# Sixteen heads between two expert layers: the first head's second half squared by row on VectorE, its values split by halves, its transposes ahead of two projections, and smaller moves at both ends and at both feed-forward starts

## The chip, the cores and the metric

One Trainium2 chip, one core. The metric is the device time of one launch in microseconds (us). Of the kernel before there are three timed runs and one profiled execution, which is an execution of its own with a time of its own.

## The reference, cut to what matters

```python
x = L0_attn_x                                   # (1, 1024, 256)
x = x + 0.5 * ffn(_layernorm(x), gate_w, gate_b, w1, w2, w3, sw1, sw2, sw3)
x = x + attn(_layernorm(x), Wq, Wk, Wv, Wproj, q_rms_w, k_rms_w, subln_w)
x = x + 0.5 * ffn(_layernorm(x), gate_w, gate_b, w1, w2, w3, sw1, sw2, sw3)

def attn(x, ...):                               # 16 heads of width 128
    q = rmsnorm(x @ Wq, q_rms_w); k = rmsnorm(x @ Wk, k_rms_w); v = x @ Wv
    scores = q @ k.T / sqrt(128) - slope[head] * distance, causal
    y = rmsnorm(softmax(scores) @ v, subln_w)
    return y @ Wproj

def ffn(x, ...):                                # 8 experts of width 176 and a shared one
    scores = sqrt(softplus(x @ gate_w.T)); the best 2 of (scores + gate_b) give cw
    return sum_e (cw[:, e] * silu(x @ w1[e].T) * (x @ w3[e].T)) @ w2[e].T + shared(x)
```

## The kernel before

All 1024 tokens stay in SBUF as eight blocks of 128 (`x`, index `tb`; `TB = 8`, `HB = 4` blocks to a half). Every engine runs its own hand-written program, and they meet only at semaphores, so an instruction that waits holds up whatever stands behind it on its engine. Products that need more than one pass of precision use a high and a low part (`xT_hi` and `xT_lo`, `v_hi` and `v_lo`, and so on): ScalarE (ACT) copies a result out of PSUM as the high part, VectorE (DVE) or GpSimd (POOL) subtracts it to get the low part, and TensorE (PE) multiplies hi by hi, hi by lo and lo by hi.

The program has three stretches.

1. **First feed-forward, `ffn(0)`.** A half of the normalised `x` is written as `xn`, transposed by `transpose_stream(m)`, evicted by `stream_hi(m)` (ACT) and `stream_lo(m)` (DVE). `m` counts the halves: 0 and 1 feed `ffn(0)`, 2 and 3 the heads, 4 and 5 `ffn(1)`. Each half has two chunks of 128 channels (`c`). `logits(half)` multiplies the transposed half by the gate weights, a chain of some twenty small instructions on DVE and ACT chooses experts from it, and `up` and `back` do the large products.
2. **Sixteen heads, `run_heads`.** `body(i)` works on head `i` in eight steps `t`: `transpose_p`, `score(i, t + 2)`, two blocks of the next head's projection (`project_qkv(n, 2t)` and `(n, 2t + 1)`, with `n = i + 1`, for `t < 4`) and `values`. On ACT the same step evicts projections (`qkv_row`), takes the exponential (`exp`) and copies transposed weights (`pt_hi`). On DVE it adds the bias and takes the row minimum (`bias_and_min`) and makes `pt_lo`. Query and key rows are scaled by their RMS: POOL squares them (`square_qk`), DVE sums (`qk_sum`), ACT takes the root (`qk_rsqrt`), POOL multiplies (`scale_qk`), and PE transposes the scaled rows (`transpose_half`). For head 0 alone the second half of this comes just in front of and inside `body(0)`, and both of its transposes stand in step 1 (`half_steps(0) == (1, 1)`).
3. **Second feed-forward, `ffn(1)`,** like the first, then the output. `stay_busy` issues products of the identity with no reader.

The waits that matter at the change are these. `score(0, 3)` waits until `bias_and_min(0, 2)` has emptied the score banks. `score(0, 4)` waits for the low part of the second-half queries, made from the transposes of step 1. `qkv_row(1, 0)` on ACT waits for `v_lo` of head 0. `logits(half)` waits for both `xT_lo` chunks of its half. The last wait on SyncE (SP) is for the two output transfers.

## Time and profile before

| | us |
|---|---|
| three timed runs | 699.30, 701.22, 702.67 (median 701.22) |
| profiled execution, its own time | 699.54 |
| its span, first to last instruction | 697.7 |
| PE busy | 666.0 (95%) |
| DVE busy | 510.3 (73%) |
| ACT busy | 464.1 (67%) |
| POOL busy | 307.0 (44%) |

The span and the engines' busy times are of the profiled execution. Its own time is 1.84 us longer than its span, which is what lies around the first and the last instruction. The mean granted clock of TensorE over the span is 0.998 of full speed. A busy share is a mean over the whole span. A stretch of it in which an engine waits for another one can only be seen in a window.

### The profile page before, as it was taken

The numbers are of one execution on the slowest core, as the hardware profiler recorded it, in microseconds if no ns is written. First come the engines' busy times: TensorE is split into PE (matmuls) and PEld (weight loads), VectorE is DVE, ScalarE is ACT, GpSimd is POOL, SyncE is SP. The second block draws the span as 40 slices with busy tenths as digits, with TensorE's granted clock in tenths as the row PEclk, the third lists the DMA queues.
The fourth block names the chain that finished last, engine by engine and source line by source line (L and its number), as shares of the span: only waits on it lengthen the run. The fifth ranks groups of instructions, "written<-read, shape, count | busy, mean of one in ns | idle before, by whom it ended". The sixth has DMA issues, their size and how long they took to land.

```text
span 697.7 us, 13813 instructions
## 1 busy us (share of the span) xinstructions
PE 666.0 (95%) x4550; PEld 623.2 (89%) x4550; DVE 510.3 (73%) x1207; ACT 464.1 (67%) x1024; POOL 307.0 (44%) x193
## 2 busy tenths in 40 slices
PE   3999997899999999999999999999999998979997
PEld 2788887899999999999999999999999997958886
DVE  5756654668796877878687787868778788766654
ACT  6455756778677777868777786867778676554442
POOL 4176625535354353545345444534544430204662
PEclk9999999999999999999999999999999999999999
DMA  6292000001000000000000010000000001007500
GB/s 202 95 241 81 1 1 24 0 24 31 9 24 8 24 8 23 30 8 23 8 23 8 23 30 8 23 8 23 8 0 8 8 1 48 1 1 186 149 30 31
DMA packets 18321, 25.81 MB, mean 37 GB/s; under 512 B 2704, under 2 KB 10096, under 8 KB 18288
## 3 DMA queue, kind: packets, MB, share of 16 engines
q1 hardware_dynamic: 18288, 25.38, 12.9%
q8 instruction: 19, 0.31, 0.2%
q14 instruction: 14, 0.11, 0.1%
HBM read 24.26 MB, written 1.11 MB: 36 GB/s over the span
## 4 chain that ended last, share of the span: by engine, by line
PE 81%; DVE 8%; ACT 5%; issue 3%; POOL 2%; DMA 1%; DVEq 0%; SPq 0%; POOLq 0%; ACTq 0%
PE ps L1182 19%; PE ps L1315 14%; PE ps L1282 13%; PE ps L1206 9%; PE ps L1290 8%; PE ps L1365 6%; PE ps L1238 5%; PE ps L1341 4%; POOL ff_h L500 1%; DVE pT_lo L945 1%; DVE pT_lo L1006 1%; ACT srow L687 1%; PE ps L1192 1%; DMA qT_hi<-cw_dram 1%; ACT kT L629 1%
## 5 line engine op out<-in xcount | busy, mean ns | idle before, releaser
L1006 DVE TENSOR_TENSOR pT_lo<-ps,pT_hi 128x512 fp32r<-128x512 f32 (+1 forms) x192 | 101.7, 552 | 68.3 <-ACT pT_hi L694 68.3
L485 POOL TENSOR_TENSOR sq<-qkv 128x1024 f32<-128x1024 f32 x32 | 60.6, 1894 | 149.1 <-ACT qkv L593 149.1
L593 ACT ACTIVATE qkv<-ps 128x384 f32<-128x384 f32 x128 | 62.5, 488 | 87.5 <-PE ps L1182 85.2
L1282 PE MATMUL ps<-kT,qT_hi 128*128 128x512 f32 (+3 forms) x384 | 108.8, 364 | 6.6 <-DVE neg_max L995 3.4
L687 ACT ACTIVATE srow<-srow,neg_max 128x128 f32<-128x128 f32 (+7 forms) x128 | 99.2, 775 | 21.6 <-DVE neg_max L995 20.9
L995 DVE CUSTOM_DVE_ANT_0 srow<-ps,alibi 128x128 f32<-128x128 f32 (+7 forms) x128 | 96.3, 753 | 6.3 <-issue 6.3
L491 POOL TENSOR_TENSOR qkv<-qkv,qk_r 128x1024 f32<-128x1024 f32 x32 | 60.7, 1898 | 77.1 <-ACT qk_r L708 77.1
L694 ACT ACTIVATE pT_hi<-ps 128x512 fp32r<-128x512 f32 (+1 forms) x192 | 86.1, 483 | 8.1 <-PE ps L1290 7.5
L1315 PE MATMUL ps<-pT_lo,v_hi 128*128 128x256 f32 x320 | 90.0, 281 | 0.0
L1315 PE MATMUL ps<-pT_hi,v_hi 128*128 128x256 f32 x320 | 89.9, 281 | 0.0
L1315 PE MATMUL ps<-pT_hi,v_lo 128*128 128x256 f32 x320 | 89.9, 281 | 0.0
L1290 PE MATMUL ps<-ident,srow 128*128 128x128 f32 x576 | 85.6, 276 | 1.1 <-ACT srow L687 0.7
L1182 PE MATMUL ps<-w_hi,xT_hi 128*128 128x384 f32 x240 | 82.4, 344 | 0.8 <-DVE xT_lo L855 0.8
L1182 PE MATMUL ps<-w_lo,xT_hi 128*128 128x384 f32 x240 | 80.8, 337 | 0.0
L1182 PE MATMUL ps<-w_hi,xT_lo 128*128 128x384 f32 x240 | 80.8, 337 | 0.0
L1282 PEld LDWEIGHTS ps<-kT,qT_hi 128*128 128x128 f32 x384 | 63.0, 191 | 12.9 <-DVE neg_max L995 4.3
L1290 PEld LDWEIGHTS ps<-ident,srow 128*128 128x128 f32 x576 | 67.1, 142 | 3.4 <-ACT srow L687 0.9
L1282 PE MATMUL ps<-kT,qT_lo 128*128 128x128 f32 (+2 forms) x192 | 65.7, 342 | 0.0
L869 DVE TENSOR_TENSOR srow<-ps,ff_s 128x512 f32<-128x512 f32 x52 | 35.5, 690 | 40.7 <-ACT ff_s L603 28.5
L1315 PEld LDWEIGHTS ps<-pT_lo,v_hi 128*128 128x128 f32 x320 | 61.0, 191 | 0.0
L1315 PEld LDWEIGHTS ps<-pT_hi,v_hi 128*128 128x128 f32 x320 | 61.0, 191 | 0.0
L1315 PEld LDWEIGHTS ps<-pT_hi,v_lo 128*128 128x128 f32 x320 | 60.9, 190 | 0.0
(179 smaller groups left out, 1719.6 us busy)
## 6 DMA issues: line engine op xcount, KB each, us to landing
raw<-w_qkv SPq DMA_DIRECT2D x16, 384.0 KB, 3.0
raw<-w_proj SPq DMA_DIRECT2D x16, 128.0 KB, 2.1
qT_hi<-cw_dram SPq DMA_DIRECT2D x8, 256.0 KB, 6.6
qT_lo<-cw_dram SPq DMA_DIRECT2D x8, 224.0 KB, 5.2
raw<-w_down SPq DMA_DIRECT2D x2, 768.0 KB, 6.6
x<-x_in SPq DMA_DIRECT2D x2, 512.0 KB, 4.1
qT_lo<-cw_dram SPq DMA_DIRECT2D x8, 128.0 KB, 5.3
qT_lo<-cw_dram SPq DMA_DIRECT2D x4, 256.0 KB, 5.4
```

The lines of the kernel that those rows point to most:

```text
L485: pool.tensor_tensor(sq[:, :, :], qk, qk, ALU.mult).then_inc(s_sq, 1)
L491: pool.tensor_tensor(qk, qk, r, ALU.mult).then_inc(s_qkn, 1)
L593: act.activation(qkv[:, tb, :], ps[:, M_BANK + tb % 2, 0:3 * D], ACT.Copy).then_inc(s_row, 1)
L687: act.activation(row, row, ACT.Exp, bias=neg_max[:, par, t:t + 1], scale=-1.0, accum_out=row_sum[:, par, t:t + 1]).then_inc(s_exp, 1)
L694: act.activation(pair_part(pT_hi, t, b0, nb), chunk_bank(t, c, nb), ACT.Copy).then_inc(s_pthi, 1)
L995: dve.tensor_tensor_reduce(out=srow[:, P * ROW_AT[t]:P * ROW_AT[t] + k], in0=scores[:, score_at(t):score_at(t) + k], in1=alibi[:, par, T - ...
L1006: dve.tensor_tensor(pair_part(pT_lo, t, b0, nb), chunk_bank(t, c, nb), pair_part(pT_hi, t, b0, nb).bitcast(F32), ALU.subtract).then_inc(s_ ...
L1182: last = pe.matmul(ps[:, M_BANK + tb % 2, 0:3 * D], a[:, c, tb * P:(tb + 1) * P], b[:, c, :], start=m == 0, stop=m == last_of)
L1206: last = pe.matmul(ps[:, bank, :], weights[:, c, jt * P:(jt + 1) * P], part[:, c, half * HT:(half + 1) * HT], start=n == 0, stop=n == 3)
L1282: last = pe.matmul(out_, a[:, par, q], b[:, par, k], start=n == 0, stop=n == 2)
L1290: last = pe.transpose(ps[:, PT_BANK + (FIRST[t] + c) % 2, b * P:(b + 1) * P], srow[:, (ROW_AT[t] + b0 + b) * P:(ROW_AT[t] + b0 + b + 1) * ...
L1315: last = pe.matmul(out_, a[:, par, s, :], b[:, PAIR_AT[u] + s, first:], start=s == 0 and m == 0, stop=s == blocks - 1 and m == 2, skip_gro ...
```

## The change

Nothing that is computed changes. What changes is on which engine some work runs and in what order.

* **Head 0, second half.** POOL's `square_qk(0, 1)` and DVE's `qk_sum(0, 1)` go. In their place DVE takes each block as its row is evicted (`first_row_squares(tb)`): two instructions with an accumulator for each block, eight in all. `values_hi(0)` and POOL's split of the values become two halves each, the first half of each ahead of the second half's rows.
* **Head 0, step 0 and 1.** `bias_and_min(0, 2)` moves ahead of `pt_lo(0, 0)` on DVE. The two transposes of step 1 move ahead of both projections of that step on PE, and their evictions on ACT ahead of the two `qkv_row`.
* **First projection of the second half.** `project_qkv(0, 4)` does its four `xT_hi` products first, with a wait for each chunk.
* **`logits`.** The two `xT_hi` products first, waits by chunk. In `ffn(1)` the first `up_a` product moves ahead of `transpose_stream(5)` and the first `up_b` product ahead of `logits(1)`. DVE makes both chunks of `stream_lo(4)` ahead of `normalise(5)`. `stay_busy` ahead of it has 5 products where it had 10.
* **Start.** ACT normalises one block, then takes the second half's `norm_factors(1)`, then the other three blocks. DVE's `prepare_small` stands ahead of `normalise(1)`.
* **End.** The second output transfer of 512 KB becomes two of 256 KB, the first of them after the first of the last two additions.

```diff
@@ sync @@
-            for half in range(2):
-                sp.wait_ge(s_acc, 2 * 3 + 2 * half)
-                sp.dma_start(out[half * HT:(half + 1) * HT, :]...
+            for added, first, end in ((2, 0, HB), (3, HB, HB + 2), (4, HB + 2, TB)):
+                sp.wait_ge(s_acc, 4 + added)
+                sp.dma_start(out[first * P:end * P, :]...
@@ gpsimd @@
-            square_qk(0, 1)
-            pool.wait_ge(s_vhi, 1)
-            pool.tensor_tensor(v_lo[:, 0, :, :], qkv[:, :, 2 * D:3 * D], v_hi[:, 0, :, :].bitcast(F32), ALU.subtract)\
-                .then_inc(s_vlo, 1)
+            for half in range(2):
+                pool.wait_ge(s_vhi, half + 1)
+                blocks = half_blocks(half)
+                last = pool.tensor_tensor(v_lo[:, 0, blocks, :], qkv[:, blocks, 2 * D:3 * D],
+                                          v_hi[:, 0, blocks, :].bitcast(F32), ALU.subtract)
+            last.then_inc(s_vlo, 1)
             scale_qk(0, 1)
@@ scalar @@
-            normalise(0)
+            normalise(0, (0,))
             norm_factors(1)
+            normalise(0, range(1, HB))
...
+                    if t == half_steps(i)[0] == half_steps(i)[1]:
+                        second_half(i, par, 0)
+                        second_half(i, par, 1)
                     if nxt and t < HB:
                         qkv_row(n, 2 * t)
...
             stream_hi(3)
+            first_values_hi(0)
             exp(0, 0, 0)
             for tb in range(HB, TB):
                 qkv_row(0, tb)
                 if tb == HB:
                     exp(0, 0, 1)
-            values_hi(0, 0)
+            first_values_hi(1)
             qk_rsqrt(0, 1)
@@ vector @@
+            prepare_small()
             normalise(1)
-            prepare_small()
...
+            def first_row_squares(tb):
+                dve.wait_ge(s_row, tb + 1)
+                for a in range(2):
+                    at = 2 * (tb - HB) + a
+                    part = qkv[:, tb, a * D:(a + 1) * D]
+                    last = dve.tensor_tensor_reduce(out=sq[:, tb - HB, a * D:(a + 1) * D], in0=part, in1=part, scale=1.0,
+                                                    scalar=0.0, op0=ALU.mult, op1=ALU.add,
+                                                    accum_out=qk_ss[:, 1, at:at + 1])
+                if tb == TB - 1:
+                    last.then_inc(s_qkss, 1)
...
+                    if leading(i, t):
+                        bias_and_min(i, par, t + 2)
                     if att and t < 7:
                         pt_lo(i, t)
...
-            qk_sum(0, 1)
+            for tb in range(HB, TB):
+                first_row_squares(tb)
...
-            stream_lo(4, (0,))
+            stream_lo(4)
             normalise(5)
-            stream_lo(4, (1,))
             stream_lo(5)
@@ tensor @@
+                terms = [(c, a, b) for c in range(CC) for a, b in ((xT_hi, whi), (xT_hi, wlo), (xT_lo, whi))]
+                if first:
+                    terms = [term for part in (xT_hi, xT_lo) for term in terms if term[1] is part]
...
-                    transpose_stream(5)
-                    product(A_BANKS[0], up_a, units[0][2], 0).then_inc(s_a, 1)
+                    product(A_BANKS[0], up_a, units[0][2], 0).then_inc(s_a, 1)
+                    transpose_stream(5)
+                    product(B_BANKS[0], up_b, units[0][2], 0).then_inc(s_b, 1)
                 logits(1)
-                if f == 1:
-                    product(B_BANKS[0], up_b, units[0][2], 0).then_inc(s_b, 1)
...
-            stay_busy(10, 2)
+            stay_busy(5, 2)
```

How the orders change at the three places that matter is read from the instruction lists of the two programs. First PE in `body(0)`, step 1, before. The rows are the transposes of weights (`ident,srow`), `score(0, 3)` (`kT,qT`), the end of `project_qkv(1, 3)` and, last, the transposes of the scaled keys and queries (`ident,qkv`). Eight rows of the two projections stand in between.

```order
L1290 MATMUL ps<-ident,srow 128x128 x2
L1282 MATMUL ps<-kT,qT_hi 128x512 x2
L1282 MATMUL ps<-kT,qT_lo 128x512
L1182 MATMUL ps<-kT,xT_hi 128x384 x2
L1182 MATMUL ps<-kT,xT_lo 128x384
...
L1341 MATMUL ps<-ident,qkv 128x128 x8
L1290 MATMUL ps<-ident,srow 128x128 x3
```

The same place on PE after the change.

```order
L1319 MATMUL ps<-ident,srow 128x128 x2
L1311 MATMUL ps<-kT,qT_hi 128x512 x2
L1311 MATMUL ps<-kT,qT_lo 128x512
L1370 MATMUL ps<-ident,qkv 128x128 x8
L1212 MATMUL ps<-kT,xT_hi 128x384 x2
L1212 MATMUL ps<-kT,xT_lo 128x384
```

The eight transposes have moved from behind the two projections to the place right behind `score(0, 3)`.

Second, DVE between the second bias row of head 0 and `pt_lo(0, 1)`, before. `L814` is `qk_sum(0, 1)`, `L1006` is `pt_lo`, `L995` is `bias_and_min`.

```order
L1122 COPY regroup<-fold_ident 128x128
L814 TENSOR_REDUCE qk_ss<-sq 128x8
L1006 TENSOR_TENSOR pT_lo<-ps,pT_hi 128x128
L993 MEMSET carrier 128x1
L995 ISA srow,neg_max<-ps,alibi 128x384
L995 ISA neg_max 128x1
```

The same stretch of DVE after the change. The squares stand there as eight pairs of `L1014` rows, of which one pair is shown.

```order
L1148 COPY regroup<-fold_ident 128x128
L1014 ISA sq,qk_ss<-qkv 128x128
L1014 ISA qk_ss 128x1
...
L1002 MEMSET carrier 128x1
L1004 ISA srow,neg_max<-ps,alibi 128x384
L1004 ISA neg_max 128x1
L1027 TENSOR_TENSOR pT_lo<-ps,pT_hi 128x128
```

The one reduction has become eight pairs, and the bias row of block 2 now stands ahead of `pt_lo(0, 0)`.

Third, PE at the start of `ffn(1)`, before. `gw` are the gate's logits, `ident,srow` is `transpose_stream(5)`, `up_a` and `up_b` are the first two large products.

```order
L1153 MATMUL ps<-ident 128x128 x10
L1192 MATMUL ps<-xT_hi,gw 128x512
L1192 MATMUL ps<-xT_lo,gw 128x512
...
L1159 MATMUL ps<-ident,srow 128x128 x8
L1206 MATMUL ps<-xT_hi,up_a 128x512
...
L1192 MATMUL ps<-xT_hi,gw 128x512
...
L1206 MATMUL ps<-xT_hi,up_b 128x512
```

The same place on PE after the change.

```order
L1179 MATMUL ps<-ident 128x128 x5
L1222 MATMUL ps<-xT_hi,gw 128x512 x2
L1222 MATMUL ps<-xT_lo,gw 128x512 x2
L1236 MATMUL ps<-xT_hi,up_a 128x512
...
L1185 MATMUL ps<-ident,srow 128x128 x8
L1236 MATMUL ps<-xT_hi,up_b 128x512
...
L1222 MATMUL ps<-xT_hi,gw 128x512 x2
L1222 MATMUL ps<-xT_lo,gw 128x512 x2
```

The first large product of each kind now stands around the transposes, and the second logits behind both.

## Rows read from the trace of the kernel before

**Rows 1.** The page's chain that ended last, by engine.

```profile
PE 81%; DVE 8%; ACT 5%; issue 3%; POOL 2%; DMA 1%; DVEq 0%; SPq 0%; POOLq 0%; ACTq 0%
```

**Rows 2.** Busy time by stretch: stretch, length, engines, granted clock, DMA share, GB/s.

```profile
112.00:125.00 13.00, 9.14 (x56) 8.46 (x55) 5.79 (x16) 7.05 (x17) 7.95 (x4) 1.00 0.01 3
150.00:181.00 31.00, 31.00 (x228) 30.08 (x227) 24.63 (x61) 23.22 (x55) 14.39 (x8) 1.00 0.06 18
629.00:693.00 64.00, 64.00 (x377) 56.06 (x375) 36.67 (x52) 28.10 (x47) 34.20 (x22) 1.00 0.38 100
```

**Rows 3.** PE in order of time, head 0: start, busy, what, [idle before, releaser].

```profile
107.00 0.46 PE L1182 MATMUL ps<-w_hi,xT_hi 128*128 128x384 f32 x1 [0.80 <-DVE xT_lo L855]
...
117.22 0.73 PE L1282 MATMUL ps<-kT,qT_hi 128*128 128x512 f32 x2 [2.39 <-DVE neg_max L995]
...
118.02 0.51 PE L1182 MATMUL ps<-kT,xT_hi 128*128 128x384 f32 x2
...
120.11 1.03 PE L1341 MATMUL ps<-ident,qkv 128*128 128x128 f32 x8
...
122.93 0.62 PE L1282 MATMUL ps<-kT,qT_hi 128*128 128x384 f32 x2 [1.46 <-DVE qT_lo L1011]
```

**Rows 4.** ACT, POOL and DVE in order of time, the same stretch.

```profile
111.89 0.49 ACT L593 ACTIVATE qkv<-ps 128x384 f32<-128x384 f32 x1 [0.55 <-PE ps L1182]
...
112.46 1.90 POOL L485 TENSOR_TENSOR sq<-qkv 128x1024 f32<-128x1024 f32 x1 [5.83 <-ACT qkv L593]
...
114.31 2.35 POOL L537 TENSOR_TENSOR v_lo<-qkv,v_hi 128x1024 fp32r<-128x1024 f32 x1
114.39 1.22 DVE L814 TENSOR_REDUCE qk_ss<-sq 128x8 f32<-128x1024 f32 x1 [4.66 <-POOL sq L485]
...
115.64 0.30 ACT L705 ACTIVATE qk_ln<-qk_ss,epst 128x8 f32<-128x8 f32 x1 [2.17 <-DVE qk_ss L814]
...
116.60 0.55 DVE L995 CUSTOM_DVE_ANT_0 srow<-ps,alibi 128x384 f32<-128x384 f32 x1
116.62 1.90 POOL L491 TENSOR_TENSOR qkv<-qkv,qk_r 128x1024 f32<-128x1024 f32 x1
```

**Rows 5.** Nearest rows for the new pieces, from the timeline and POOL's groups.

```profile
105.02 1.09 ACT L586 ACTIVATE xT_hi<-ps 128x512 fp32r<-128x512 f32 x2 [0.28 <-PE ps L1159]
106.87 0.28 DVE L995 CUSTOM_DVE_ANT_0 srow<-ps,alibi 128x128 f32<-128x128 f32 x1
107.08 0.08 DVE L995 DVE_READ_ACCUMULATOR2_ANT neg_max<- 128x1 f32 x1
L519 POOL TENSOR_TENSOR wp_lo<-raw,wp_hi 128x256 fp32r<-128x256 f32 x15 | 11.1, 739 | 6.1 <-ACT wp_hi L721 6.1
```

**Rows 6.** The start, in order of time.

```profile
7.74 2.07 ACT L578 ACTIVATE ysq<-x,shift,rstd 128x256 f32<-128x256 f32 x4
...
10.27 1.38 DVE L847 TENSOR_SCALAR srow<-x,mv,rstd 128x256 f32<-128x256 f32 x4 [2.09 <-ACT rstd L564]
...
11.95 1.22 DVE L823 TENSOR_TENSOR gw<-gw 128x16 fp32r<-128x16 f32 x1
```

**Rows 7.** The start of the second feed-forward, in order of time.

```profile
610.29 1.38 DVE L847 TENSOR_SCALAR srow<-x,mv,rstd 128x256 f32<-128x256 f32 x4
611.59 0.68 DVE L855 TENSOR_TENSOR xT_lo<-ps,xT_hi 128x512 fp32r<-128x512 f32 x1
...
613.42 1.04 PE L1159 MATMUL ps<-ident,srow 128*128 128x128 f32 x8
...
616.15 0.47 PE L1192 MATMUL ps<-xT_hi,gw 128*128 128x512 f32 x1 [0.78 <-DVE xT_lo L855]
```

**Rows 8.** The end, and the page's landing times of two sizes.

```profile
694.39 0.39 SPq L436 DMA_DIRECT2D out<-x  x1
raw<-w_proj SPq DMA_DIRECT2D x16, 128.0 KB, 2.1
out<-x SPq DMA_DIRECT2D x2, 512.0 KB, 3.0
```

More of the change, by code:

```diff
@@ L737, in values_hi, with first_values_hi @@
                 act.activation(v_hi[:, par, :, :], qkv[:, :, 2 * D:3 * D], ACT.Copy).then_inc(s_vhi, 1)
+            def first_values_hi(half):
+                act.wait_ge(s_row, HB * (half + 1))
+                blocks = half_blocks(half)
+                act.activation(v_hi[:, 0, blocks, :], qkv[:, blocks, 2 * D:3 * D], ACT.Copy).then_inc(s_vhi, 1)
             def body(i, it, par):
@@ L849, in normalise, with stream_lo @@
                 last.then_inc(s_xn, 1)
-            def stream_lo(m, columns=range(CC)):
-                for c in columns:
+            def stream_lo(m):
+                for c in range(CC):
                     dve.wait_ge(s_xThi, CC * m + c + 1)
@@ L1089, in body @@
                         y_lo(i, 0)
-                    if att and t < TB - 2:
+                    if att and t < TB - 2 and not leading(i, t):
                         bias_and_min(i, par, t + 2)
@@ L1178, in project_qkv @@
                 whi, wlo = weights_of(n)
[L1179 to L1184 removed]
+                terms = [(c, a, b) for c in range(CC) for a, b in ((xT_hi, whi), (xT_hi, wlo), (xT_lo, whi))]
+                if first:
+                    terms = [term for part in (xT_hi, xT_lo) for term in terms if term[1] is part]
+                for m, (c, a, b) in enumerate(terms):
+                    if first:
+                        pe.wait_ge(s_xThi if a is xT_hi else s_xTlo, CC * 3 + c + 1)
+                    last = pe.matmul(ps[:, M_BANK + tb % 2, 0:3 * D], a[:, c, tb * P:(tb + 1) * P], b[:, c, :],
+                                     start=m == 0, stop=m == last_of)
                 last.then_inc(s_qkv, 1)
@@ L1189, in logits @@
                     pe.wait_ge(s_gw, 2)
-                    pe.wait_ge(s_xTlo, CC * (4 * f + half + 1))
-                    for n, (c, part) in enumerate((c, part) for c in range(CC) for part in (xT_hi, xT_lo)):
-                        last = pe.matmul(ps[:, G_BANK + half, :], gw2[:, c, :], part[:, c, half_columns(half)],
-                                         start=n == 0, stop=n == 3)
+                    for part, ready in ((xT_hi, s_xThi), (xT_lo, s_xTlo)):
+                        for c in range(CC):
+                            pe.wait_ge(ready, CC * (4 * f + half) + c + 1)
+                            last = pe.matmul(ps[:, G_BANK + half, :], gw2[:, c, :], part[:, c, half_columns(half)],
+                                             start=part is xT_hi and c == 0, stop=part is xT_lo and c == CC - 1)
                     last.then_inc(s_lgT, 1)
```

34 lines of the change are left out of this document (14 added, 20 removed).

## The prediction, as it was put on record

> **What bounds the kernel now.** I read the chain that ended last first: PE has 81% of it [rows 1]. Then the busy time by stretch: in 150:181 and in 629:693 PE is busy for the whole of the window, and granted the full clock, 2.4 GHz [rows 2]. The heads and the second feed-forward are thus PE's, and none of their products is taken away, so a microsecond won ahead of them is won for the whole span, and one won on another engine inside them is worth nothing. In 112:125 PE is busy for 9.14 of 13 us [rows 2]. PE's own rows name the idle time there: 0.80 us before the first projection of the second half, 2.39 us before `score(0, 3)`, 1.46 us before `score(0, 4)` [rows 3], together 4.65 us. The last view is the order of time on the other engines at these waits, at the start, at the start of `ffn(1)` and at the end [rows 4, 6 to 8].
>
> **First projection.** PE waits until 107.00 for the second chunk of `xT_lo` [rows 3]. The four `xT_hi` products need only ACT's two evictions, which end at 105.02 + 1.09 = 106.11 [rows 5]. They go ahead in the 0.80 us that PE was idle, and the two `xT_lo` products end the block. The wait shrinks to perhaps 0.1 us: gain 0.7, bounds 0.4 and 0.8. The rows of blocks 4 to 7 leave PE and ACT by this much earlier, the last at 112.38 - 0.75 = 111.6 [rows 4].
>
> **The scale factors of the second half.** Before: last row out at 112.38, squares on POOL 1.90, sum on DVE 1.22, root on ACT from 115.64, scaling on POOL not before 116.62, because the value split (2.35) stands there first; scaled rows at 118.52 [rows 4]. After: DVE squares block by block. No row shows this instruction with two inputs in SBUF; the nearest is the 128x128 bias row with its accumulator read, 0.28 us, the read beginning 0.21 us after it and taking 0.08 [rows 5]. A pair thus costs between 0.21 and 0.36 us. Eight pairs are 1.7 to 2.9 us, but six are hidden, since the rows come about a microsecond apart and DVE has 4.66 us idle there [rows 4]. Only the last block's two pairs are on the path, 0.4 to 0.7 us: sums at 112.2. ACT has by then copied the second half of the values, about half of the 1.09 us that two 128x512 evictions took [rows 5], and the two small instructions of the root end 0.55 us later, at 112.8. POOL's half split costs between 0.74 us (256 wide, [rows 5]) and 2.35 us (1024 wide, [rows 4]); I take 1.3, by the width. It starts when ACT has copied the values, 112.2, and ends at 113.5. The first half was done before, in the 5.83 us that POOL sat idle [rows 4]. Scaling, 1.90, ends at 115.4 instead of 118.5.
>
> **Step 1 of head 0.** `bias_and_min(0, 2)` no longer waits behind `pt_lo(0, 0)`, which waited for ACT, which waited for the root. It starts after the squares at 112.2 and ends near 112.9. PE reaches `score(0, 3)` at 117.22 - 2.39 - 0.75 = 114.1, so the 2.39 us go. The score takes 0.80 (117.22 to 118.02, [rows 3]): 114.9. Now the moved transposes stand first, and what is behind them on PE, both projections, waits for POOL until 115.4: a new wait of 0.5 us. Then transposes, 0.9 us as far as PE is held, both projections, 2.09 us (118.02 to 120.11, [rows 3]), and three short transposes, 0.4: 118.9. `score(0, 4)` needs the evicted and split queries. Before, these were ready 122.93 - (120.11 + 1.03) = 1.8 us after the transposes; now at 116.4 + 1.8 = 118.2, behind the projections. So PE starts `score(0, 4)` at about 118.9 instead of 122.93, **4.0 us earlier**; I take 3.9 with the first projection in it. Lower bound: a half split of 2.35 and squares of 0.7 move the scaling to 116.8, and 2.6 are left. Upper bound: 4.65, no new wait. On ACT the two `qkv_row` of step 1 stand behind the moved evictions, but their projections come later too, so they wait for PE, not for the queue.
>
> **The start of `ffn(1)`.** The two chunks of `xT_lo` in front delay `normalise(5)` by one subtraction: it starts 0.6 us after 610.29 and ends at 612.3, not 611.67. But `transpose_stream(5)` had not begun then: it stood behind `logits(0)` until 613.42 [rows 7]. `logits(0)` and the first large product now end at about 612.3, and the transposes follow at once: 1.1 us earlier, and so do their evictions. The second logits began at 616.15 with all four products; now the two `xT_hi` products are done before the last chunk of `xT_lo` is there, which takes another 0.7 us off. The experts' chain that hangs on them, and with it the first full stretch of PE, moves by **1.8 us**. Bounds 0.9 (only the transposes gain, and the product in front of the logits is in the way) and 2.3 (the four products wholly hidden). Five `stay_busy` products fewer cost nothing if the clock stays.
>
> **The start.** ACT's first block alone and then the root lets `normalise(1)` start before 10.27, where DVE waited 2.09 us for it; the other three of the four blocks, 2.07/4 each, come out 0.5 us later [rows 6]. DVE's small preparation, with an instruction of 16 columns that took 1.22 us beside POOL's cast, is out of the way before the cast begins. Gain at the second logits: some 0.5. The transposes of the first half and the cast of `up_a` behind them lose the same 0.5. Bounds -0.5 and +1.4 (the whole of `normalise(1)`); I take 0.3.
>
> **The end.** The last transfer is issued at 694.39 as before, with 256 KB. 128 KB landed in 2.1 us, 512 KB in 3.0 [rows 8]; by size 2.5. The piece in front starts 0.6 us earlier. Gain 0.4, bounds 0 and 0.6.
>
> **Sum.** 3.9 + 1.8 + 0.3 + 0.4 = 6.4 us, bounds 3.0 and 8.9, which will not all fall together. The profiled execution took 699.54 (1.84 more than its span), so it would become 693.1. The timed runs lie higher, median 701.22. The mean of all four executions is 700.7, and from there I predict 694.3.
>
> **A rule weighed.** One row speaks of two engines in each other's way: the 16-column subtraction on DVE took 1.22 us and ended when the first of POOL's two casts did [rows 6]. The Trainium skill (SBUF — State Buffer, "SBUF: two separate sides") says that a DVE instruction with two inputs in SBUF and a GpSimd instruction that reads SBUF exclude each other for the whole instruction, the one that started first going first. By that rule, the trace agrees in this row, and the squares, which have two such inputs, could be held up by POOL's split of the values.
>
> **Rivals.**
>
> *The squares meet the value split.* POOL's second half split may start while the last block's squares are still due, and DVE then stands for the rest of it, up to 1.3 us, as the 16-column row stood for 1.22. For it: both become ready within 0.1 us of each other, at 112.2. Against it: DVE's pairs start 0.5 us sooner than POOL can, and a start of DVE's in front holds only POOL, by at most 0.4. If it happens, root, scaling and `score(0, 4)` slip by about 1.2: gain 5.2, time 695.5. Chance 0.15.
>
> *The head seam gives its gain back.* After `score(0, 4)` a queue that did not move as much as PE becomes the new wait. ACT's `pt_hi(0, 2)` moves by only some 2.5 us by my schedule, and if what follows it runs on ACT's time, 2.5 of the 3.9 are left and the whole is 5.0. If the heads swallow all of it, 2.5 are left: time 698.2, no change by the bound. Against it: ACT is busy for 7.05 of 13 us there [rows 2] and waits for PE. Chance 0.08.
>
> *The change does not do what it says at `ffn(1)`.* If the chain there is set by ACT's table loads and evictions and not by the logits' inputs, 1.8 become about 0: time 696.1. The waits named are for `xT_lo` [rows 7], which speaks against it. Chance 0.08.
>
> *Slower.* The clock falls at the start of `ffn(1)`, because five products that filled a wait are gone. At 1.2 GHz every product takes twice its time. It decides from 6.4 us of PE work at half clock on; with the ten or so us of work between there and 629 at the low clock the time is 698 to 702, and if it lasts into 629:693, where PE is busy for 64 of 64 us [rows 2], above 705. Against it: after the 2.39 us of idle time in head 0 the granted clock of 112:125 is still 1.00 [rows 2, 3], and the shortened filling leaves no idle time as long. The Trainium skill (TensorE: Matmul & The Clock Gate, "What's actually happening") holds that the throttled state is the default and that activity releases it. Chance 0.03.
>
> **How the numbers follow.** The forecast has 0.66, the rivals 0.34. A gain of over 0.5% (3.5 us; about what a measurement of this kernel tells from no change) is met by the forecast, by the lock and by most of the other two faster rivals: 0.87. Within 0.5%: 0.10. Slower: 0.03. The range reaches from a gain of 8 us on the lower base (699.5 - 8 = 691.5) to one of about 3.2 us on the higher (701.2 - 3.2 = 698.0).
>
> **What would show it.** In the changed profile: the wait before `score(0, 3)` gone; a wait of about 0.5 us on POOL before the eight transposes; `score(0, 4)` near 118.7; pairs of squares of 0.2 to 0.36 us; second logits near 614.4; the span's windows of the heads as full as before. Wrong would be: scaled rows later than 117, a PE wait on DVE in steps 2 to 4 of head 0 that was not there, a granted clock below 1.00 after 610.

## The result, and the profile after

| | before | after |
|---|---|---|
| timed executions, median (us) | 701.06 (four, 699.30 to 702.67) | 692.38 (four, 692.03 to 692.63) |
| profiled execution, its own time | 699.54 | 692.63 |
| its span | 697.7 | 690.6 |
| PE busy in the span | 666.0 | 665.6 |

The ratio of after to before is 0.9863, with an interval of 0.9828 to 0.9898. The medians are 8.7 us apart and the profiled executions 6.9. The forecast was a gain of 6.4, to 694.3. The changed kernel was therefore faster than the forecast, and the pair of profiles shows less of the gain than the medians. On the later chips, where before was executed 87 times, its median was 702.67 (698.74 to 708.43), and that of the changed kernel, 15 executions with those above, 692.31 (691.20 to 693.17).

First PE in order of time around the head seam of the changed kernel, in the columns of [rows 3].

```profile
105.77 0.39 PE L1212 MATMUL ps<-w_hi,xT_hi 128*128 128x384 f32 x1
106.53 0.65 PE L1212 MATMUL ps<-w_hi,xT_lo 128*128 128x384 f32 x2
...
113.42 0.71 PE L1311 MATMUL ps<-kT,qT_hi 128*128 128x512 f32 x2
...
115.17 1.09 PE L1370 MATMUL ps<-ident,qkv 128*128 128x128 f32 x8 [0.80 <-POOL qkv L491]
...
118.44 0.60 PE L1311 MATMUL ps<-kT,qT_hi 128*128 128x384 f32 x2
```

Of the three waits of [rows 3] (0.80, 2.39 and 1.46 us) none is left. `score(0, 3)` starts at 113.42 and `score(0, 4)` at 118.44, where it was 122.93. One new wait stands in their place, 0.80 us on POOL ahead of the eight transposes. The producers answer to [rows 4, 5]:

```profile
111.26 0.63 ACT L745 ACTIVATE v_hi<-qkv 128x512 fp32r<-128x512 f32 x1
111.26 0.29 DVE L1014 CUSTOM_DVE_ANT_0 sq<-qkv 128x128 f32<-128x128 f32 x1 [0.53 <-ACT qkv L595]
111.48 0.08 DVE L1014 DVE_READ_ACCUMULATOR2_ANT qk_ss<- 128x1 f32 x1
111.70 0.55 DVE L1004 CUSTOM_DVE_ANT_0 srow<-ps,alibi 128x384 f32<-128x384 f32 x1
111.81 0.30 ACT L708 ACTIVATE qk_ln<-qk_ss,epst 128x8 f32<-128x8 f32 x1
111.97 1.29 POOL L538 TENSOR_TENSOR v_lo<-qkv,v_hi 128x512 fp32r<-128x512 f32 x1 [4.24 <-ACT v_hi L745]
113.22 1.90 POOL L491 TENSOR_TENSOR qkv<-qkv,qk_r 128x1024 f32<-128x1024 f32 x1
```

One half of the last block is squared in 0.29 us, both halves by 111.77. POOL starts its half split at 111.97, after DVE's squares, and takes 1.29. The scaling ends at 115.12, where before it ended at 118.52.

Busy time by stretch, in the columns of [rows 2]. The heads and the second feed-forward are as full as before.

```profile
107.00:121.00 14.00, 13.20 (x83) 12.61 (x83) 7.53 (x36) 9.40 (x25) 5.77 (x4) 1.00 0.09 30
145.00:176.00 31.00, 31.00 (x228) 30.07 (x226) 24.62 (x63) 23.00 (x54) 14.39 (x8) 1.00 0.06 18
622.00:686.00 64.00, 64.00 (x378) 56.16 (x376) 36.80 (x52) 28.13 (x48) 34.19 (x22) 1.00 0.35 100
```

The page's chain is still PE's: 82% where [rows 1] has 81%.

```profile
PE 82%; DVE 7%; ACT 4%; issue 3%; POOL 2%; DMA 1%; DVEq 0%; SPq 0%; POOLq 0%; ACTq 0%
```

The start of `ffn(1)`, which answers to [rows 7], and the end, which answers to [rows 8].

```profile
606.25 1.38 DVE L856 TENSOR_SCALAR srow<-x,mv,rstd 128x256 f32<-128x256 f32 x4
607.68 1.09 PE L1185 MATMUL ps<-ident,srow 128*128 128x128 f32 x8
609.54 0.63 PE L1222 MATMUL ps<-xT_hi,gw 128*128 128x512 f32 x2
610.01 0.84 PE L1222 MATMUL ps<-xT_lo,gw 128*128 128x512 f32 x2
...
686.90 0.97 SPq L436 DMA_DIRECT2D out<-x  x2
```

The transposes start at 607.68 where they started at 613.42. PE's waits ahead of the first and of the second logits are gone. What the seam is worth is read at PE's wait on the experts, before and after:

```profile
625.83 0.50 PE L1206 MATMUL ps<-xT_hi,up_a 128*128 128x512 f32 x1 [1.20 <-ACT ff_s L603]
618.95 0.50 PE L1236 MATMUL ps<-xT_hi,up_a 128*128 128x512 f32 x1 [1.11 <-ACT ff_s L605]
```

So the profiles, read by themselves, give this: 0.27 us at the start (PE's first wait on the experts ends at 24.70, not 24.98), 4.22 more by `score(0, 4)`, nothing in the heads, 2.4 more by the first full stretch of `ffn(1)` (6.88 between the two rows, less 4.49), 0.2 at the end. That is 7.1, the difference of the spans. It does not explain 8.7, and still less the 10 of the later chips.

The mean granted clock of the profiled execution of before is 0.998 and that of the changed kernel 1.00. The difference costs nothing, because it lies behind PE's last product. Windows of before, PE alone (busy, granted clock, DMA share, GB/s):

```profile
13.00:693.00 680.00, 662.96 (x4538) 1.00 0.12 32
694.00:696.00 2.00, 0.00 (x0) 0.91 0.34 115
696.00:697.70 1.70, 0.00 (x0) 0.50 0.52 174
```

### The profile page after: what moved, and what is told of

It reads as the page before. It is cut to its first block, busy times and chain, and to the rows that moved or that the text cites. A ratio compares the mean times of both kernels' runs of the same rounds, so it can differ in the third digit from the quotient of the medians.

```text
span 690.6 us, 13803 instructions
## 1 busy us (share of the span) xinstructions
PE 665.6 (96%) x4540; PEld 622.6 (90%) x4540; DVE 510.2 (74%) x1222; ACT 464.0 (67%) x1025; POOL 305.3 (44%) x193
## 3 DMA queue, kind: packets, MB, share of 16 engines
HBM read 24.26 MB, written 1.11 MB: 37 GB/s over the span
## 4 chain that ended last, share of the span: by engine, by line
PE 82%; DVE 7%; ACT 4%; issue 3%; POOL 2%; DMA 1%; DVEq 0%; SPq 0%; POOLq 0%; ACTq 0%
PE ps L1212 19%; PE ps L1344 14%; PE ps L1311 14%; PE ps L1236 10%; PE ps L1319 8%; PE ps L1394 6%; PE ps L1268 5%; PE ps L1370 4%; POOL ff_h L500 1%; DVE pT_lo L954 1%; DVE pT_lo L1027 1%; PE ps L1185 1%; DMA qT_hi<-cw_dram 1%; ACT srow L690 1%; ACT kT L631 1%
## 5 line engine op out<-in xcount | busy, mean ns | idle before, releaser
L485 POOL TENSOR_TENSOR sq<-qkv 128x1024 f32<-128x1024 f32 x31 | 58.7, 1894 | 144.8 <-ACT qkv L595 144.8
```

The lines of the kernel that those rows point to most:

```text
L485: pool.tensor_tensor(sq[:, :, :], qk, qk, ALU.mult).then_inc(s_sq, 1)
```

## The experiments

Theory 1, formed after the result: the seams give what the profiles show, and the rest is time that the kernel before loses in some executions and not in others. A rival throughout: the rest is the chip's own spread, and the gain is that of the profiles. In the expectations below, "Theory A" is at first the collision at the start and later (from `no_ffn1` on) the clock falling behind idle time of PE, which `fill_head` calls "Theory C"; "Rival B" is the chip's spread.

**One part alone.** `head_only` is the changed kernel with its edits at `logits`, at `ffn(1)`, at the start and at the end undone; `ffn1_only` is the kernel before with those of `logits` and `ffn(1)`.

> The kernel before with only the changes around head 0 (row squares, halved values, leading bias row, transposes ahead, xT_hi products first). By the profiles (the second feed-forward's start, the end and the start undone) the span should be 4.2 us under that of before: 693.5 by span, about 695.4 by its own time. Theory 1, all of the gain is what the profiled executions show (7.1 us by span): timed median 4.2 us under before. Theory 2, executions of before sometimes lose more at the idle PE of head 0 than the profiled one shows, which would be why its four runs spread over 3.4 us and the changed kernel's over 0.6: this kernel's runs stay within 1 us of each other and its median lies 5 to 6 us under before.

> The kernel before with only the changes to the logits and the start of the second feed-forward. By the profiles the span should be 2.4 us under that of before: 695.3 by span, 697.2 by its own time. Theory 1: timed median 2.4 us under before, spread like before's or like the changed kernel's at random. Theory 2 (the idle PE of head 0 makes the spread): this kernel keeps a spread of some 3 us.

Measured: `head_only` 696.73 (695.12 to 699.75, six executions), ratio 0.9911 (0.9881 to 0.9941). `ffn1_only` 699.00 (697.53 to 701.83, nine), ratio 0.9939 (0.9911 to 0.9967). Before, on the same chip, had 702.88. Neither expectation held: both parts gain more than the profiles say (6.2 and 3.9 us, where 4.2 and 2.4 were expected), and `head_only` did not stay within 1 us but spread over 4.6, its slowest at a granted clock of 1.00. What shows why is in the profiled execution of `ffn1_only`. Its span was 700.0, 2.3 longer than that of before, at a granted clock of 1.00, though its seam at `ffn(1)` was 2 us shorter. The start in order of time, DVE, POOL and the first logits of PE:

```profile
10.31 2.66 DVE L852 TENSOR_SCALAR srow<-x,mv,rstd 128x256 f32<-128x256 f32 x4 [2.09 <-ACT rstd L564]
11.31 3.02 POOL L462 CAST up_b<-alibi 128x1584 fp32r<-128x1584 bf16 x2 [8.51 <-DMA alibi<-w_up_b]
12.88 1.47 DVE L824 CAST gw<-gw 128x16 fp32r<-128x16 f32 x1
...
14.28 2.96 POOL L464 CAST pT_hi<-raw 128x3328 fp32r<-128x3328 bf16 x1
14.57 2.69 DVE L828 TENSOR_TENSOR gw<-gw 128x16 fp32r<-128x16 f32 x1
...
17.31 1.22 PE L1217 MATMUL ps<-xT_hi,gw 128*128 128x512 f32 x2 [2.33 <-DVE gw L828]
```

POOL's casts began at 11.31, when `w_up_b` had landed. The four blocks of `normalise(1)` were then not through; they ended at 12.97, in the middle of the pair of casts. The 16-column cast ended at 14.35 with that pair, the 16-column subtraction at 17.26 with the third cast, and PE's first logits had waited for it. In the profile of before, POOL began at 11.64:

```profile
11.57 0.17 DVE L819 CAST gw<-gw 128x16 fp32r<-128x16 f32 x1
11.64 2.95 POOL L462 CAST up_b<-alibi 128x1584 fp32r<-128x1584 bf16 x2 [8.84 <-DMA alibi<-w_up_b]
```

There DVE's 1.38 [rows 6] was through within 0.01 us and the 0.17 had begun, and only one instruction was held. A third of a microsecond in a landing goes with 4.1 us: PE's first wait on the experts ends at 29.08 in `ffn1_only`, at 24.98 in before. Of these, 2.8 are there when the first logits begin (17.31, not 14.52). The other 1.3 are PE's own: from the first logits to the first large product take 4.80 us where they took 3.48, with longer rows behind the 2.33 us of idle time. The changed kernel's DVE is through with all of it long before:

```profile
8.47 0.11 DVE L832 TENSOR_TENSOR gw<-gw 128x16 fp32r<-128x16 f32 x1
8.82 1.38 DVE L856 TENSOR_SCALAR srow<-x,mv,rstd 128x256 f32<-128x256 f32 x4 [0.24 <-ACT rstd L566]
...
11.33 2.95 POOL L462 CAST up_b<-alibi 128x1584 fp32r<-128x1584 bf16 x2 [8.53 <-DMA alibi<-w_up_b]
```

**One step of the head seam undone.** `no_row_squares` has POOL square the second half again, `transposes_behind` has the eight transposes behind both projections.

> The changed kernel with the squares of head 0's second half on POOL again (ahead of the second value half) and the sum on DVE. If the row squares are the core of the head gain: scaled rows 1.8 us later (near 116.9 in the trace's time), score(0,4) 1.8 us later than 118.44, span about 692.4. If the other moves carry it: score(0,4) within 0.5 us of 118.44.

> The changed kernel with the two transposes of step 1 behind both projections again, on PE and ACT. By the prediction's sum the projections would then fill the wait on POOL, but the low part of the queries is ready 1.8 us after the transposes: score(0,4) near 119.2 instead of 118.44, span 0.7 us up at 691.3. If moving the transposes is the main thing: more than 2 us.

Measured, one execution each: 693.91, and 694.82. Without the squares on DVE, PE waits in two places, 1.36 and 1.10 us, and `score(0, 4)` is at 120.28, 1.84 us later:

```profile
114.95 0.73 PE L1312 MATMUL ps<-kT,qT_hi 128*128 128x512 f32 x2 [1.36 <-DVE neg_max L1006]
117.01 1.09 PE L1371 MATMUL ps<-ident,qkv 128*128 128x128 f32 x8 [1.10 <-POOL qkv L491]
```

The 1.84 are the 1.8 that were expected. With the transposes behind, `score(0, 4)` is 1.03 us later (119.47, expected near 119.2), and then the granted clock was 0.50, the lower of its two levels (1.2 GHz), from 121 to 124: the span was 693.0 where 691.3 was expected. That was the second thing that the first pair of profiles did not show.

**The start, both ways.** `no_start` is the changed kernel with the old order at the start. `start_only` is the kernel before with the new one:

```diff
-            normalise(0)
+            normalise(0, (0,))
             norm_factors(1)
+            normalise(0, range(1, HB))
...
+            prepare_small()
             normalise(1)
-            prepare_small()
```

> The changed kernel with the old order at the start (all four blocks of ACT's first half together, DVE's normalise(1) ahead of its small preparation). Theory A (the spread of the kernel before comes in good part from the start, where POOL's cast of w_up_b meets normalise(1) on DVE in some executions and not in others): executions from 692.5 to about 697, median near 694.5, that is 2 us behind the changed kernel; where PE's first stretch begins about 4 us late, the profile shows rows of L852 with 2.6 us in place of 1.4. Rival B (the start is worth what the one profile of before showed, 0.3 us, and the spread is the chip's): median 692.7, the executions within 1 us as those of the changed kernel.

> The kernel before with the new order at the start alone. Theory A: the slowest executions of before (704 and more) disappear, the fastest stay near 698.9; median 700, about 2 us ahead of before on the same chip. Rival B: 0.3 us ahead of before, with the same spread.

> The changed kernel itself, run again beside the others for its own spread. Both theories: median 692.4 within 0.5, all executions within 1 us of each other. Its DVE rows of the start end before POOL's cast begins near 11.3, so nothing there can collide.

Measured: `no_start` 693.91 (691.38 to 697.66), `after_again` 691.86 (691.20 to 693.17), on one chip. The fastest execution of `no_start` is as fast as those of the changed kernel, the two slowest (697.40 and 697.66) lose 5.5 and 5.8 to its median, and the profiled one has DVE's long rows, and long ones on PE until 26.8:

```profile
10.42 2.57 DVE L855 TENSOR_SCALAR srow<-x,mv,rstd 128x256 f32<-128x256 f32 x4 [2.10 <-ACT rstd L566]
24.31 0.63 PE L1235 MATMUL ps<-xT_hi,up_b 128*128 128x512 f32 x1
...
27.07 0.39 PE L1235 MATMUL ps<-xT_lo,up_a 128*128 128x512 f32 x1
```

The same product is 0.63 us long in `fill_head` at a granted clock of 0.50 and 0.39 at 1.00 (from 634 to 638). So PE's first products here ran at the low level, though the view of the granted clock has 1.00 from 20 to 26 and for the whole execution. The collision costs twice: DVE's rows, and the low clock that PE's first products then have for longer. A mean granted clock does not contain this second part.

`start_only` had 701.07 (698.77 to 702.62), before 703.34 (700.06 to 706.78) there: ratio 0.9965 (0.9943 to 0.9988). Its fastest is no faster than before's fastest of all chips, 698.74, but it has none of the slow ones.

**The collision alone taken away.** `cast_waits` moves nothing on DVE or ACT. POOL waits until DVE is done:

```diff
+            pool.wait_ge(s_gw, 2)
             pool.wait_ge(s_in_b, 16)
             for c in range(CC):
                 pool.tensor_copy(up_b[:, c, 0:J], stage_b[:, c, :]).then_inc(s_cast_b, 1)
```

> The kernel before, where POOL's first cast waits until DVE has finished normalise(1) and its small preparation; no instruction of DVE or ACT is moved. Theory (cast and DVE's instructions on SBUF shut each other out; where the cast comes first, four rows of 1.4 us become 2.6): DVE's normalise row 1.38, the subtraction of 16 columns 0.11 and not 1.2, in every execution; the slowest executions (705 and more) are gone; median 1.5 to 2 us ahead of before. Rival (the long rows come from the arriving data, not from POOL): spread and median as before, the long rows appear though the cast has not begun.

```profile
10.43 1.38 DVE L848 TENSOR_SCALAR srow<-x,mv,rstd 128x256 f32<-128x256 f32 x4 [2.09 <-ACT rstd L565]
12.11 0.11 DVE L824 TENSOR_TENSOR gw<-gw 128x16 fp32r<-128x16 f32 x1
...
12.29 2.96 POOL L463 CAST up_b<-alibi 128x1584 fp32r<-128x1584 bf16 x2 [9.48 <-DVE gw L824]
```

Measured: 700.92 (698.82 to 702.42), before there 702.16, ratio 0.9971 (0.9950 to 0.9991). The gain of the median, 1.2, is under the 1.5 to 2 that I expected. The distribution is as expected: none of the 24 executions of `cast_waits` and `start_only` is above 702.65, while 44 of the 87 of before are (9 of 22 beside `cast_waits`). With the long rows and the slowest executions gone by POOL's wait alone, the collision is shown to be the cause of the slow start.

**Exclusion at the head seam.** `lock` holds POOL's first half split until row 4 is out, so that it meets DVE's squares.

```diff
             for half in range(2):
                 pool.wait_ge(s_vhi, half + 1)
+                if half == 0:
+                    pool.wait_ge(s_row, HB + 1)
```

> The changed kernel with POOL's split of the first half of the values held until row 4 is evicted, so that it runs beside DVE's squares of blocks 4 to 6. Theory of the exclusion: the two never overlap in the trace: the first square of block 4 starts at once and POOL's row begins behind it, or POOL is first and the squares wait or show about 1.3 us in place of 0.29; the later blocks catch up, and score(0,4) stays within 0.1 us. Rival (no exclusion): 0.29 for every square and 1.29 for the split, overlapping.

```profile
108.09 1.29 POOL L540 TENSOR_TENSOR v_lo<-qkv,v_hi 128x512 fp32r<-128x512 f32 x1 [1.55 <-ACT qkv L597]
...
108.11 0.38 DVE L1147 TENSOR_REDUCE fold_ident<-ident 128x32 f32<-128x128 f32 x1
108.53 0.95 DVE L1150 COPY regroup<-fold_ident 128x128 f32<-128x128 f32 x1
109.39 0.28 DVE L1016 CUSTOM_DVE_ANT_0 sq<-qkv 128x128 f32<-128x128 f32 x1
```

POOL came first. DVE's copy, 0.23 elsewhere, took 0.95, and the first square began at 109.39, 0.01 after POOL's end. The sum in front of the copy ran beside POOL at its usual 0.38. The blocks behind caught up, and the execution took 692.21. The rival "the squares meet the value split" describes a mechanism that is there. It didn't happen in the changed kernel, because DVE's last squares began at 111.26 and POOL's input came only at 111.89.

**The granted clock.** The profile of `start_only` shows where the clock falls in it. Windows, PE alone (busy, granted clock, DMA share, GB/s):

```profile
116.00:117.00 1.00, 0.00 (x0) 0.98 0.00 0
117.00:118.00 1.00, 0.61 (x2) 0.50 0.00 0
118.00:119.00 1.00, 1.00 (x4) 0.50 0.03 8
119.00:120.00 1.00, 1.00 (x5) 0.50 0.00 0
120.00:121.00 1.00, 1.00 (x6) 0.81 0.00 0
```

PE had idled for 2.40 us ahead of `score(0, 3)`, which starts at 117.39: the clock falls inside that wait. It does so in the profiles of `cast_waits` (116.8; `score(0, 3)` at 116.96) and `start_and_ffn1` (115.9; 116.40) too. So in none of the three had the wait ahead of `score(0, 4)` come yet. In the profile of `fill_head` it fell at 633 to 637 instead, behind the waits of `ffn(1)`. `fill_head` is the kernel before with small products of the identity in the two long waits; `fill_all` has the new start too, and such products ahead of both logits of `ffn(1)`.

```diff
+                        if isinstance(i, int) and i == 0 and t == 1:
+                            stay_busy(8, X_BANK[0])
+                        if isinstance(i, int) and i == 0 and t == 2:
+                            pe.wait_ge(s_ttr, 4)
+                            stay_busy(5, 0)
                         score(i, par, t + 2)
```

> The kernel before with small products put into PE's two long waits of head 0 (8 ahead of score(0,3), 5 ahead of score(0,4), behind the wait for its bias), so that PE isn't idle there for over 1.5 us. Theory C (the idle time at the head seam lets the granted clock fall in some executions, as in the run with the transposes behind, where 121 to 124 had 0.50): granted clock of the span 0.998 or more in every execution, the median about 1 us ahead of before; what spread is left is that of the start. Rival B: same median and spread as before, or slower by the products.

> The kernel before with the new order at the start, and PE's idle time filled with small products at both seams: 9 and 5 in head 0, 5 more ahead of the first logits of ffn(1), 3 ahead of the second. Nothing useful is sooner than in the start-only kernel. Theory (the spread that the start does not explain is the granted clock falling behind PE's idle time, at the head seam in one execution, at the start of ffn(1) in another): the granted clock of every execution is 0.998 or more, all within 1 us of one another, median 699.2, that is 2 us ahead of the start-only kernel and 4 ahead of before. Rival (the dips come at random, or from something other than idle time): clocks of 0.993 to 0.996 are still there, median 700.5 to 701.

Measured: `fill_head` 702.03 (699.05 to 706.50), mean granted clock 0.9963, ratio 0.9979 (0.9957 to 1.0002). `fill_all` 699.65 (698.86 to 702.34), 0.9977, ratio 0.9965 (0.9941 to 0.9990); 4 of its 12 executions still had 0.996 or less, and in its profile the clock fell at 628, behind two waits on the experts (1.19 and 0.73 us) that the changed kernel has too (1.11 and 0.73). `cast_waits` has a second fall there, at 629. The expectation of 0.998 in every execution failed in both. `fill_head` is 1.3 us ahead of before, with an interval that includes none, and `fill_all` 1.4 ahead of `start_only`, where 2 were expected.

**The two seams apart, on one chip.** `no_ffn1` is the changed kernel without the edits of `logits`, `ffn(1)`, `stream_lo` and `stay_busy`; `start_and_ffn1` is the kernel before with those and with the start.

> The changed kernel without all its edits of logits, feed-forward start, xT_lo order and stay_busy. By the traces the seam of ffn(1) is worth 2.3 us: 694.2 at full clock. Theory A (the clock falls behind idle time of PE at either seam, independently): some executions have one dip (0.998 or 0.996) that the changed kernel has not, mean clock 0.998, median 694.9. Rival (dips belong to the head seam alone): clocks as in the changed kernel, median 694.2.

> The kernel before with the edits at the start and at ffn(1), but none at the head seam. At full clock 698.8 less 2.3: 696.5. Theory A: about half of the start-only kernel's clock loss stays (mean clock 0.998), median 697.5. Rival (dips belong to the head seam alone): mean clock 0.996 as in the start-only kernel, median 698.7.

> The changed kernel once more, so that the other three have it on the same chip: median 691.5 to 692.4, mean granted clock 0.999.

Measured: `changed_beside` 692.38 (691.62 to 692.94), `no_ffn1` 695.37 (694.67 to 696.53), `start_and_ffn1` 698.14 (697.78 to 700.49, ratio 0.9942, 0.9920 to 0.9964). The `ffn(1)` and `logits` edits are worth 3.0 us. By the profiles 2.4 of it lie at `ffn(1)` (the wait of PE on the experts moves from 621.80 to 618.71, the heads' end by 0.72, and 3.09 less 0.72 is 2.37). The rest lies ahead, 0.5 of it at PE's first wait on the experts (24.77 and 24.26). The order of the logits in `ffn(0)`, which I had not sized, may be worth something there, but it isn't shown: the same wait ends at 24.70 and 25.14 in the other two profiles of the changed kernel, and at 24.67 in `head_only`, which has the old order.

The clocks settle more than the medians. One fall while PE works, as from 117 to 120 in `start_only`, takes 0.0024 off the mean of an execution. The stretch behind PE's last product takes up to 0.0020 off it in the profiles and costs nothing. So 0.998 can be either, and 0.996 or less is more than that last stretch alone. An execution with a mean granted clock of 0.996 or less was seen in 82 of 156 executions of kernels with the old head seam (before 46 of 87, `start_and_ffn1` 10 of 12, `start_only` and `cast_waits` 7 of 12 each, `fill_head` 5 of 12, `fill_all` 4 of 12, `ffn1_only` 3 of 9), and in 2 of 60 of those with the new one, `no_ffn1` among them (0 of 6). In the profiles a fall while PE works is in 5 of 7 with the old head seam and in 1 of 13 with the new one. `head_only` and `no_ffn1` have the old `ffn(1)` and none at 0.996 or less (0 of 12), `start_and_ffn1` has the new one and 10 of 12. So most of the loss hangs on the head seam. Single falls at `ffn(1)` in the changed kernel are not excluded.

**Which part of the seam.** `behind_timed` is `transposes_behind` again, with its 1.8 us of idle time of PE ahead of `score(0, 4)`; `behind_filled` fills it with 7 small products.

> The changed kernel with the eight transposes behind both projections again, the kernel of the one look before, now timed. At full clock 1.0 us behind the changed kernel: 693.3. Theory A (PE's idle time in front of score(0,4), 1.86 us, lets the granted clock fall behind it): nearly every execution has one or two dips, mean clock 0.997, median 694.7. Rival (the dip of that look was chance): mean clock 0.999 as in the changed kernel, median 693.5.

> The same kernel with 7 small products of the identity put into that idle time, behind the wait for the bias; score(0,4) is not sooner. Theory A with any product of PE as a cure: mean clock 0.999, median 693.3, over a microsecond ahead of the kernel without them. Theory A2 (small products do not count as the large ones do): the dips stay, mean clock 0.997 and median 694.7 as without them. Rival (chance): both kernels 693.3.

Measured: 693.82 (692.84 to 694.56), clock 0.9997, and 693.47 (693.10 to 694.08), clock 0.9993. The expectation of Theory A (nearly every execution with a fall, clock 0.997, median 694.7) failed, and filling the wait made no difference that these runs tell from none. The fall seen in `transposes_behind` did not return in six executions, at least none to 0.996, though the wait was there:

```profile
120.16 0.62 PE L1311 MATMUL ps<-kT,qT_hi 128*128 128x384 f32 x2 [1.81 <-DVE qT_lo L1032]
```

So with 1.8 us of idle time at this place alone the fall was seen in one execution of seven. The old seam had 2.39 and 1.46 close together, after 0.80, and where a profile shows the clock fall at the seam, it falls inside the 2.39. Whether that wait alone is enough, and why filling the two long ones helped little, stays open.

**A version beyond the change.** `dve_scale` moves the second half's scaling to DVE, behind the leading bias row, since POOL's queue is what PE waits for (0.80).

```diff
+            def first_scale():
+                dve.wait_ge(s_qkr, 2)
+                qk = qkv[:, HB:TB, 0:2 * D].rearrange("p b (a d) -> p b a d", a=2)
+                r = qk_r[:, 1, :].rearrange("p (b a) -> p b a", a=2).unsqueeze(3).to_broadcast([P, HB, 2, D])
+                dve.tensor_tensor(qk, qk, r, ALU.mult).then_inc(s_qkn, 1)
```

> The changed kernel with the scaling of the first head's second half moved from POOL to DVE, behind the leading bias row. The root is ready near 112.8; POOL's split of the second half of the values runs until 113.26, and the scaling has its two inputs in SBUF. Theory (the two exclude each other): the scaling's row on DVE ends at 114.4 whether it starts at 112.8 or 113.3, PE's wait before the eight transposes (0.80) shrinks to under 0.1, score(0,4) at 117.7 instead of 118.44: median 0.7 us ahead of the changed kernel, 691.2. Without exclusion it ends at 113.9, and PE's part is the same, since PE is not there before 114.4.

> The changed kernel with the second half's scaling on DVE, on the same chip as the changed one. Its earlier trace had score(0,4) 0.51 us sooner, 0.72 where PE's time before the seam is taken off. If that is carried through the heads: 0.5 to 0.9 us faster than the changed kernel, 691.0. Rival (the heads swallow it): the same within 0.2.

```profile
112.21 1.30 POOL L538 TENSOR_TENSOR v_lo<-qkv,v_hi 128x512 fp32r<-128x512 f32 x1 [4.23 <-ACT v_hi L744]
...
112.62 1.96 DVE L1097 TENSOR_TENSOR qkv<-qkv,qk_r 128x1024 f32<-128x1024 f32 x1
```

The row spans 112.62 to 114.58 and contains POOL's split until 113.51. PE's wait is gone, and `score(0, 4)` is at 117.93, 0.51 sooner (117.7 was expected). Timed: 691.53 (691.07 to 691.91), and on the second chip 691.86 (691.15 to 693.94) beside 692.38 of the changed kernel. The ratios to before there are 0.9858 and 0.9859, with intervals of 0.003 on either side. A gain of 0.5 is what the medians say, and the runs don't tell it from none.

## Why the prediction was off, step by step

**First projection.** The mechanism was right. The four `xT_hi` products run from 105.77, the `xT_lo` ones from 106.53, with no wait. The last row was due 0.75 earlier and came 1.16 earlier (it ends at 111.22, not 112.38), of which 0.27 are the start: 0.9 where 0.7 was forecast, just above the upper bound of 0.8.

**Scale factors of the second half.** Right within 0.5 us at each step: sums at 111.8 (forecast 112.2), half split 1.29 (1.3), scaled rows at 115.12 (115.4). `no_row_squares` shows what the squares are worth, 1.84 of the seam.

**Step 1 of head 0.** Right. `score(0, 3)` without a wait, a new wait of 0.80 on POOL (forecast 0.5), `score(0, 4)` at 118.44 (118.7 to 118.9). The head term was 3.9 and measured 4.2.

**`ffn(1)`.** The mechanism was right, 1.8 was too small: 2.4 by the profiles and by `no_ffn1`, just above the upper bound of 2.3. The "second logits near 614.4" left out that everything ahead moves as well: 616.15 less the 4.5 us of the heads and 1.8 is 609.8, and they began at 609.54. The same reordering in `ffn(0)` had no term, and no run shows what it is worth.

**The end.** 0.2 measured, 0.4 forecast; 256 KB landed in 2.3 us, where I took 2.5. The 2.3 are the median of the two transfers. From the end of the last addition to the end of the span there are 3.1 us (687.48 to 690.6), where there were 3.4 (694.36 to 697.7); why the gain is not larger stays open.

**The start: the step that failed.** I took 0.3, with -0.5 and +1.4 as bounds, from the one row of 1.22 us [rows 6]. I read it as what the instruction loses, and it was the mildest case of a collision whose outcome hangs on when `w_up_b` lands. In the profiled executions the term was 0.27 and looked right. In the profiled executions of `ffn1_only` and `fill_head` the same order cost 4.1 and 5.5 us (PE's first wait on the experts ends at 29.08 and 30.50), and in that of `no_start` 4.3 (by the spans, 695.6 and 691.3 of `after_again`). Over many executions it costs 1.8 us in the mean, as worked out below, which is above the upper bound of 1.4. The sum was made against one execution in which it cost next to nothing, and then set on a mean, 700.7, in which it had already cost something; the change takes that away too.

**What had no term: the clock of before.** This is the second step that failed. I had the clock as a risk for the changed kernel (0.03) and read 1.00 in one trace as "does not fall". That trace was read rightly, and it was one in which the clock did not fall while PE worked. In 87 executions of before the mean granted clock is 0.9957, which at 703 us is 3.0 us below the full one; in 15 of the changed kernel it is 0.9995, 0.3 below. Part of both lies behind PE's last product and costs nothing. Eight profiled executions have the old end, and this part takes 0 to 0.0020 off their means, 0.6 us in the average; in the twelve with the new end the average is 0.3. That leaves an estimated 2.4 us for before and nothing for the changed kernel.

Put together as an estimate, for the means over all chips: 703.05 less 692.24 is 10.8. The clock accounts for 2.4. The 24 executions of `start_only` and `cast_waits` have a mean of 701.02 and 2.75 us of clock below the full one, 0.25 less than before; they are 2.0 us ahead, so the collision accounts for 1.8. The remaining 6.6 are the seams and the end, for which the profiles have 6.8 and the forecast's terms without the start had 6.1. So of the 4.4 us that the forecast of 6.4 was short of 10.8, 2.4 are the clock, 1.5 the start and 0.5 the seams. Against the first four executions of before (8.7) it was short by 2.3; their clocks, one excepted, are not on record, so this smaller miss is not divided.

**The rule weighed, and the rivals.** I used the rule where it would have cost something, at the squares. The trace has DVE ahead there and no collision. The rows that were held at the start are of three kinds: a scaling by a column (2.66 in place of 1.38), a cast (1.47 in place of 0.17) and a subtraction of two tensors (2.69 in place of 0.11). The Trainium skill (SBUF — State Buffer, "SBUF: two separate sides") says that GpSimd is shut out by, and shuts out, a DVE instruction in a two-port mode or, where GpSimd reads SBUF, one with two inputs in SBUF; the trace agrees for the subtraction, with these numbers, and no run here shows in which mode the other two ran. So the exclusion mattered in what before lost to it. "The head seam gives its gain back" fell: the 4.5 us reach the end of the heads whole. "Nothing at `ffn(1)`" fell by `no_ffn1`. "Slower by the clock" fell: the profile has no low clock between 610 and PE's last product, and none of the 15 executions has a mean of 0.996 or less.

## What to carry to other kernels

A profile is one execution. If the timed executions of a kernel spread by a per cent, ask first what in the trace is decided by a landing a third of a microsecond sooner or later, and whether the change takes that away; its gain is then larger in the median than in a pair of profiles. A tiny instruction that takes ten times its usual time beside another engine's long one is the sign to look for, and moving it out of the way is worth more than its own row. Compare the mean granted clock over many executions, not in one trace, before a seam with idle time of PE is called free of cost, and look where the low stretch lies: behind PE's last product it costs nothing. At the start of an execution look at the length of PE's rows too, since the mean can leave that stretch out.

## What was not expected of the hardware

* A DVE instruction of 16 columns took up to 2.69 us (0.11 alone) beside POOL's cast of 128x3328. Beside POOL's subtraction of 128x512 a reduction (0.38) kept its time, and a copy (0.95 for 0.23) did not.
* The granted clock falls to 0.50 at the head seam in some executions of a program and not in others of the same one. The mean clock of an execution takes values such as 0.998, 0.996, 0.993 and 0.990.
* Products at the start of an execution ran at the low level until 26.8 us (0.63 us a row, then 0.39) in an execution whose mean granted clock is given as 1.00.
* A product of `stay_busy` in the source is two rows of PE of about 0.12 us each.
